# Half of one gather tile in 56 moved from GpSimd to single-row fetches by SyncE, in an edge-message kernel

**Trace summary.** The page is one execution under the profiler, slowest core; times in us unless marked ns, Lnnn a source line. Parts: engine busy times, 40 slices in busy tenths (PEclk is TensorE's granted clock), DMA queues, the critical chain, the costliest instruction groups (busy, mean ns, idle before and its releaser), DMA issues. The chain is left out here.

```text
span 4000.2 us, 63254 instructions
## 1 busy us (share of the span) xinstructions
PE 3284.7 (82%) x15396; PEld 2214.4 (55%) x15396; DVE 2850.4 (71%) x8139; ACT 1361.9 (34%) x2122; POOL 2974.9 (74%) x3141
## 2 busy tenths in 40 slices
PE   7888878888888888887888888888888787888887
PEld 6555555555555555555555555555555555555554
DVE  5766666777777777777777777777777767777776
ACT  3333333333333333333333333333333333333332
POOL 3777777777777777777777777777777777777775
PEclk8888888888878888888888887888887888788787
DMA  7222222222222222222222222222222222222221
GB/s 221 60 59 59 59 59 63 63 63 63 61 63 63 63 63 63 61 63 62 63 63 63 62 62 63 63 63 63 63 61 63 62 63 62 63 62 62 62 63 54
DMA packets 250512, 263.75 MB, mean 66 GB/s; under 512 B 106968, under 2 KB 200354, under 8 KB 250354
## 3 DMA queue, kind: packets, MB, share of 16 engines
q0 software_dynamic: 100000, 205.00, 18.3%
q1 hardware_dynamic: 137568, 52.01, 5.1%
q10 hardware_dynamic: 12914, 6.40, 0.5%
HBM read 241.29 MB, written 28.21 MB: 67 GB/s over the span
## 5 line engine op out<-in xcount | busy, mean ns | idle before, releaser
L547 POOL DMA_INDIRECT rows<-projected,idx x3125 | 2970.3, 951 | 986.3 <-issue 930.7
L686 PE MATMUL win_ps<-msg,one_hot 128*64 128x256 f32 x6250 | 938.4, 424 | 546.8 <-DVE msg L1104 545.7
L858 ACT ACTIVATE h<-hid_ps,bias 128x448 f32<-128x448 f32 x896 | 568.3, 634 | 1448.7 <-PE hid_ps L649 884.1
L670 PE MATMUL w_ps<-w_diag,h 128*128 128x256 f32 x3136 | 988.7, 447 | 0.0
L686 PEld LDWEIGHTS win_ps<-msg,one_hot 128*64 128x64 f32 x6250 | 404.4, 144 | 984.7 <-DVE msg L1104 642.0
L1091 DVE TENSOR_TENSOR dot<-rows,unit_ps 128x384 f32<-128x384 f32 x784 | 431.2, 550 | 561.2 <-DMA rows<-projected,idx 561.0
L670 PEld LDWEIGHTS w_ps<-w_diag,h 128*128 128x128 f32 x3136 | 724.5, 231 | 126.3 <-issue 24.0
L1095 DVE TENSOR_TENSOR msg<-w_ps,rows 128x256 f32<-128x256 f32 x784 | 329.3, 420 | 230.2 <-PE w_ps L670 224.8
L1098 DVE TENSOR_REDUCE dot_sum<-dot 128x128 f32<-128x384 f32 x784 | 457.0, 583 | 0.0
L649 PE MATMUL hid_ps<-emb,w_groups 128*128 128x224 f32 x1792 | 433.0, 391 | 9.9 <-issue 9.3
L1100 DVE TENSOR_TENSOR msg<-w_ps,rows 128x384 f32<-128x384 f32 x784 | 429.3, 548 | 0.0
(11 more groups left out here) (124 smaller groups left out, 2720.4 us busy)
## 6 DMA issues: line engine op xcount, KB each, us to landing
rows<-projected,idx POOLq DMA_INDIRECT x3125, 2.5
old_sum<-node_sum SPq DMA_DIRECT2D x112, 64.0 KB
node_sum<-new_sum SPq DMA_DIRECT2D x112, 64.0 KB
ln_in<-node_sum SPq DMA_DIRECT2D x98, 64.0 KB, 1.9
node_sum<-in_x SPq DMA_DIRECT2D x1, 6250.0 KB, 23.3
out_nodes<-ln_out SPq DMA_DIRECT2D x97, 64.0 KB
x_ring<-in_x ACTq DMA_DIRECT2D x24, 256.0 KB, 4.0
projected<-proj SPq DMA_DIRECT2D x24, 256.0 KB, 4.2
```

Of the source, the lines that this page charges most:

```text
L547: pool.indirect_dma_start(rows[b][g][:, v - g * GT, :], None, table[:, :], bass.IndirectOffsetOnAxis(ap=idx[b][:, v:v + 1], axis=0))\
L670: last = nc.tensor.matmul(bank[:, 2 * P * j:2 * P * (j + 1)], h2[b][:, t * P:(t + 1) * P], w2_diag[:, :], start=False, stop=j == GT // 2 - 1)
L686: last = nc.tensor.matmul(win_ps[s * WINDOW:(s + 1) * WINDOW, 0:MSG], one_hot[b][:, v, :], msg[g][:, v - g * GT, 0:MSG], start=v < 2, stop ...
L858: nc.scalar.activation(to[:, i * HCOL:(i + 1) * HCOL], hid_ps[n % 2][:, 0:HCOL], ACT.Silu, bias=bias01[:, layer:layer + 1]).then_inc(hid_c ...
```

**Timings so far.**

| what | value |
|---|---|
| profiled execution, its own time | 4002.03 us |
| its span in the trace | 4000.2 us |
| busy: GpSimd (POOL) | 2974.9 us (74%) |
| busy: TensorE matmul (PE) | 3284.7 us (82%) |
| busy: VectorE (DVE) | 2850.4 us (71%) |
| busy: ScalarE (ACT) | 1361.9 us (34%) |
| mean granted TensorE clock | 0.834 |
| DMA busy share of the 16 engines, most slices | 20% |
| median from issue to landing of `ln_in` | 1.9 us |
| SyncE's waits for `new_sum` (store of the window) | 1910.3 us, 112 times |
| SyncE's waits for `ln_out` (store of the tile) | 751.2 us, 96 times |

**Task.**

```python
emb = _radial_embedding(edge_length)            # 8 gaussians of the edge's length
h = silu(emb @ mlp_w0 + mlp_b0); h = silu(h @ mlp_w1 + mlp_b1)
w = (h @ mlp_w2 + mlp_b2).reshape(-1, 4, MUL)   # MUL = 32
xs = s @ W_up0 / f32(MUL) ** 0.5                # s, v: the two parts of the node's 128 features
xv = jnp.einsum('nmc,mk->nkc', v, W_up1) / f32(MUL) ** 0.5
ss = xs[senders]                                # gather: one row of 128 floats for each edge
vv = xv[senders]
m0 = w[:, 0] * ss
m1 = w[:, 1][:, :, None] * ss[:, :, None] * Y1[:, None, :]   # Y1: sqrt(3) times the edge's unit vector
m2 = w[:, 2][:, :, None] * vv
m3 = w[:, 3] * (jnp.einsum('emc,ec->em', vv, Y1) / SQ3)
msg_s = segment_sum(concat([m0, m3]), receivers)
msg_v = segment_sum(concat([m1, m2]), receivers)
# ... projected by W_out0, W_out1, divided by 16, added to x
return _layernorm(x + out)
```

**Change tried.** SyncE gets a new function `fetch_rows`. In the even chunk 2k and again in the odd chunk 2k + 1, after the loads of edge rows, it reads 32 sender numbers from HBM into registers and issues 32 DMAs, each of one row of the table, into partitions 64 to 95 (even chunk) and 96 to 127 (odd chunk) of the last tile of chunk 2k + 1. GpSimd's gather of that tile covers partitions 0 to 63 alone. VectorE waits for the 64 single rows before it makes the last group of an odd chunk. The last chunk has no such tile. GpSimd issues as many gathers as before.

```diff
--- before.py
+++ after.py
@@ -237,6 +237,8 @@
         unit_ready = sem("unit_ready")
         rows_free = sem("rows_free")
         gathered = [[sem(f"gathered{b}{g}") for g in range(GROUPS)] for b in range(2)]
+        sp_rows = sem("sp_rows")
+        sp_rows_free = sem("sp_rows_free")
         hid_ready = sem("hid_ready")
         hid_copied = sem("hid_copied")
         w_ready = sem("w_ready")
@@ -373,6 +375,23 @@
                     r = r_flat[c * CHUNK + whole * GROUP:EDGES].rearrange("(a j) -> a j", a=1)
                     sp.dma_start(r_in[b][whole:whole + 1, 0:rest], r).then_inc(done, 16)
 
+            def fetch_rows(k, at, q):
+
+                c = 2 * k + 1
+                if at == 1 and q == 2:
+                    for ring in range(RING):
+                        sp.wait_ge(proj_saved[ring], 16 * (NODE_GROUPS // RING) + (32 if ring == 0 else 0))
+                if q == 2 and from_chunk(at, 2):
+                    sp.wait_ge(msg_ready, GROUPS * (c - 1))
+                    sp.sem_inc(sp_rows_free, 1)
+                _, picked = nc.values_load_multi_w_load_instructions(src2[bass.ds(c * V + V - 1, 1), 32 * q:32 * q + 32],
+                                        engines=(mybir.EngineType.SP,), min_val=0, max_val=NODES - 1,
+                        skip_runtime_bounds_check_because="the senders are nodes")
+                for i, node in enumerate(picked):
+                    e = 32 * q + i
+                    sp.dma_start(rows[1][GROUPS - 1][e:e + 1, GT - 1, :], table[bass.ds(node, 1), :])\
+                      .then_inc(sp_rows, 16)
+
             def const(dst_ap, src_ap, signal=const_loaded):
                 sp.dma_start(dst_ap, src_ap).then_inc(signal, 16)
 
@@ -426,6 +445,10 @@
                 first_node = sp.value_load(dst_flat[0:1, bass.ds(c * CHUNK, 1)], min_val=0, max_val=NODES - 1)
                 if has_next(at, 2):
                     load_rows(k + 1, b, None if at is None else at + 2)
+                if b == 0 and has_next(at, 2):
+                    fetch_rows(k, None if at is None else at + 1, 2)
+                elif b == 1 and has_next(at, 1):
+                    fetch_rows(k, at, 3)
                 if from_chunk(at, 1):
                     sp.wait_ge(window_saved, 16 * c)
                 else:
@@ -544,8 +567,9 @@
 
                         pool.sem_inc(rows_free, 1)
                     for v in group_tiles(at, g):
-                        pool.indirect_dma_start(rows[b][g][:, v - g * GT, :], None, table[:, :],
-                                                bass.IndirectOffsetOnAxis(ap=idx[b][:, v:v + 1], axis=0))\
+                        n = P // 2 if b == 1 and v == V - 1 else P
+                        pool.indirect_dma_start(rows[b][g][0:n, v - g * GT, :], None, table[:, :],
+                                                bass.IndirectOffsetOnAxis(ap=idx[b][0:n, v:v + 1], axis=0))\
                             .then_inc(gathered[b][g], 16)
 
             each_chunk(pool, chunk)
@@ -1081,7 +1105,14 @@
                 c = 2 * k + b
                 n = GROUPS * c + g
                 w_bank = w_ps[(b + g) % 2]
-                dve.wait_ge(gathered[b][g], 16 * GT * k + 16 * len(group_tiles(at, g)))
+                if b == 1 and g == GROUPS - 1:
+                    if at != CHUNKS - 1:
+                        dve.wait_ge(gathered[b][g], 16 * GT * (k + 1))
+                        dve.wait_ge(sp_rows, 16 * (P // 2) * (k + 1))
+                    else:
+                        dve.wait_ge(gathered[b][g], 16 * GT * k + 16 * len(group_tiles(at, g)))
+                else:
+                    dve.wait_ge(gathered[b][g], 16 * GT * k + 16 * len(group_tiles(at, g)))
                 dve.wait_ge(unit_ready, c + 1)
                 m_blocks = msg[g][:, :, :].rearrange("p v (k f) -> p v k f", f=MUL)
                 w_blocks = w_bank[:, :].rearrange("p (v k f) -> p v k f", v=GT, f=MUL)
```

**Estimate beforehand.** GpSimd was taken to bound the chunks, its gathers filling 3957 us; delays on the SyncE–VectorE loop, 94 x 12 = 1130 us, less up to 26 us on GpSimd, add some 1100 us: 5100 us, 8 times in 10 between 4200 and 5650.

**After the run.** New time over old: 1.341, so slower.

The changed kernel takes 5362.84 us (median of 4, 5361.26 to 5365.52) against 3998.93 us before (4 runs on the same chip): ratio 1.341, 95% interval 1.3387 to 1.3433. The profiled execution has a span of 5360.7 us and a mean granted TensorE clock of 0.756. The loss is 1363.9 us, on average 12.4 us for each of the 110 chunks in which SyncE fetches rows.

A forecast was written before the change was run, and what follows sets the result against it.

The forecast's parts named there:

- The loop and its slack: SyncE–VectorE loop: ln_in is about 5.8 us early; a 16 us fetch ahead of it adds about 10.5 us per chunk.
- The price of a row: SyncE's fetch: small loads start 0.41 us apart, 0.32 us of it the issue; 32 take about 13 us.
- The forecast's rival: SyncE's fetch: one-row issues far below 0.32 us, all under 5.8 us; about 3980 us (faster by over 0.2%: 0.14).
- The read of the numbers: SyncE, ahead of the row fetches: a second register load takes about 3 us per chunk.
- The chunks that pay: The 94 chunks that both fetch and normalize pay 12 us each, 1130 us.
- The late rows: VectorE's last group of odd chunks waits for rows landing then: 1.5 us more per chunk on average.
- GpSimd's saving: Halving the rows of 55 gathers gives back at most 26 us, almost nothing if their cost is mostly fixed.
- Who waits: GpSimd would stand waiting for free row buffers; no size given.

**Why the direction and the size were right, and which steps were off.**

The main cause of the 1363.9 us is where the fetch stands in SyncE's order. It holds back the load of the tile to be normalized (`ln_in`), the load of the old window and the store of the leftover receivers (`left_row`) by 18.4 us in every chunk that fetches; VectorE waits for them; and SyncE begins its next chunk only after VectorE's next window. With the same fetches issued after the store of the normalized tile, in time in which SyncE had waited for the window, the whole change took 3992.36 us against 4000.66.

- **The loop and its slack.** The forecast was that `ln_in`, about 5.8 us early, would come late and make each chunk longer by what exceeds that slack. This held: fetches of 8.4 and 18.4 us into a tile that nobody reads cost 2.3 and 12.5 us in each of the 94 chunks that also normalize, one to one beyond the slack. The way from the window to normalizing grew by 2.3 and 11.8 us, so the slack was 6.1 to 6.6 us, and the forecast had it too low by up to 0.8. About 0.35 us of that is its reading: it added the 1.9 us from issue to landing to the end of the issue of `ln_in`, but they count from its start (in the changed kernel the load issued at 3049.28 is there at 3051.02, 1.74 us later, where the median is 1.7).
- **The price of a row.** Forecast 0.41 us from the spacing of two small loads; measured 13.16 / 32 = 0.41 us. That it agrees so well is luck: the row's DMA instruction is 0.228 us where the load's was 0.32, the address arithmetic and the gaps make up the difference, and other neighbouring loads of the same queue start 0.49 to 0.54 us apart. The forecast's rival, a one-row issue so cheap that the fetch fits in the slack, was wrong for that reason: 8 rows and their read already exceed it.
- **The read of the numbers: mis-sized.** Forecast about 3 us, by the gap for one number; the fetch as a whole was then given as 16 us, and the 10.5 us charged beyond the slack of 5.8 stand for 16.3. The read took 5.2 us, because it loads 32 registers (3.64 us) after a pointer (1.04 us).
- **The chunks that pay: a wait was missed.** Forecast 94, those with a fetch and a normalized tile. The first ones without any `ln_in` pay too, 12.4 us each in chunks 1 to 15, because VectorE also waits until the store of `left_row` has landed (9.4 us with nobody waiting for the rows), and because of the late rows (3.0 us). With the fetch behind the loads and ahead of that store alone the kernel still took 4853.7 us, and VectorE waited 1257.8 us for that store.
- **The late rows: too dear.** Forecast 1.5 us for each of the 94 chunks. A fetch whose rows nobody waits for took 5312.65 us against 5362.84, but by the traces 45 of these 50 us lie in the first 15 chunks. In the 94 the way from the window to normalizing was 30.1 us against 29.3, so the late rows delay VectorE by 0.8 us; the chunk as a whole was as long in both, 47.7 us, since without the wait for the rows VectorE waited longer for the edge weights. Why it did is open.
- **GpSimd's saving.** At most 26 us were allowed, if the gather went by rows. It does not: 0.90 us for 64 rows against 0.94 for 128, and the halved gather alone saved 0.8 to 8 us. The Trainium skill, DMA: Bandwidth & Descriptors, section "Anatomy of one DMA — SWDGE (gpsimd) path", says of descriptor generation that many descriptors can be emitted before their number shows; this trace agrees, with 0.04 us for 64 rows.
- **Who waits: wrong.** The forecast had GpSimd wait for free row buffers. It waited 1398.0 us for the indices, which VectorE makes at the start of the chunk before, and 28.7 us for buffers.

The sum gave 12 us for 94 chunks, 5100 us. In these chunks it was 12.6 us each: the fetch was 2.1 us longer than forecast, but the slack up to 0.8 us larger and the late rows 0.7 us cheaper. That these nearly cancelled is luck. The 15 chunks that were left out are 186 us of the 263 us that the forecast fell short, the 94 cost some 50 us more than forecast, and GpSimd gave back next to nothing of the 26 us that had been taken off.

Open is why the change with the fetch moved gained 0.12 to 0.31%, somewhat more than the 0.02 to 0.20% of the halved gather alone; the two intervals overlap, and no run separates them.

**What to carry to other kernels.**

Before work is given to an engine that idles, find what stands behind it in that engine's order and who waits for it: SyncE idled 25 us of 35 in each chunk and could still not take 18 us at this place, while it could take them at another. When the first wait of such a loop is moved out of the way, look for the second, here a store that guards a buffer; moving only the two loads gave back a third. And before a gather is shortened, compare the time of a short one with a long one: if it is nearly all fixed, only fewer gathers help.

**What the runs showed of the hardware beyond that.**

- An indirect gather of 64 rows took 0.90 us on GpSimd and one of 128 rows 0.94 us.
- A register load from HBM on SyncE took 0.62 us for one register and 3.64 us for 32, after 1.02 to 1.04 us for its pointer.
- A one-row DMA with its address from a register was issued every 0.41 us, of which 0.228 us was the DMA instruction; 3520 of them beside the gathers did not lengthen the gathers (951 ns before, 949 ns with the fetch moved).
